# Preparing a graph kernel's two slot loops: features before the overflow selection, one table load fewer, weights built inside the loop

**Trace summary.** The page is one execution under the profiler, slowest core; times in us unless marked ns, Lnnn a source line. Parts: engine busy times, 40 slices in busy tenths (PEclk is TensorE's granted clock), DMA queues, the critical chain, the costliest instruction groups (busy, mean ns, idle before and its releaser), DMA issues.

```text
span 487.1 us, 8601 instructions; the slowest of 8 cores (483.7 to 487.1 us)
## 1 busy us (share of the span) xinstructions
PE 360.3 (74%) x2799; PEld 312.0 (64%) x2799; DVE 353.7 (73%) x1216; ACT 275.9 (57%) x736; POOL 200.2 (41%) x177
## 2 busy tenths in 40 slices
PE   1624274586466999685956499998789986599997
PEld 1424131475445899583546399997589975499996
DVE  3878778789989987868999828985989546842211
ACT  4632394897236865275854944436577539666432
POOL 6012123621453995422766111312389743672110
PEclk9965555699569999896777789999999999689999
DMA  6384000001002110000000000005321000000001
GB/s 136 90 230 133 2 0 1 0 7 44 0 1 80 66 55 5 6 1 0 1 0 1 1 1 2 0 2 151 95 66 66 3 5 0 1 2 1 1 1 43
DMA packets 20874, 15.85 MB, mean 33 GB/s; under 512 B 3984, under 2 KB 17936, under 8 KB 20816
## 3 DMA queue, kind: packets, MB, share of 16 engines
q1 hardware_dynamic: 20816, 15.16, 11.2%
HBM read 13.97 MB, written 1.18 MB: 31 GB/s over the span
## 4 chain that ended last, share of the span: by engine, by line
PE 50%; DVE 24%; ACT 8%; issue 5%; DVEq 4%; DMA 4%; SPq 3%; POOL 1%; ACTq 0%
PE n_bank_d L2007 7%; PE n_bank_d L2200 4%; PE n_bank_d L2201 4%; PE n_bank_d L2202 4%; PE n_bank_b L1984 4%; PE n_bank_c L1984 3%; PE n_bank_c L2202 3%; PE n_bank_c L2201 2%; PE n_bank_c L2200 2%; DMA all_W<-in_L_gnn_W 2%; PE n_bank_d L2014 2%; PE n_bank_a L2027 2%; DMA v_spread<-slot_rows 2%; PE n_bank_b L2327 2%; DVE n_bank_a L1431 2%
## 5 line engine op out<-in xcount | busy, mean ns | idle before, releaser
L563 POOL TENSOR_TENSOR v_prstd<-v_pvar,all_neg_half 128x8 f32<-128x8 f32 x22 | 38.8, 1762 | 41.9 <-DVE v_pvar L1427 41.9
L655 POOL TENSOR_TENSOR v_fT_low<-v_fT_whole,v_fT 128x256 fp32r<-128x256 f32 (+1 forms) x26 | 20.6, 793 | 72.4 <-ACT v_fT L833 72.4
L557 POOL TENSOR_TENSOR v_diag<-v_value,all_ident 128x512 f32<-128x512 f32 x40 | 41.2, 1049 | 3.1 <-PE n_bank_d L2014 3.1
L1838 DVE TENSOR_TENSOR v_sd_low<-v_sd_whole,v_sd 128x512 fp32r<-128x512 f32 x16 | 13.5, 846 | 39.0 <-ACT v_sd L818 39.0
L885 ACT ACTIVATE v_msg<-n_bank_a 128x512 f32<-128x512 f32 x44 | 25.3, 592 | 26.7 <-PE n_bank_a L2027 22.7
L2007 PE MATMUL n_bank_d<-v_diag,v_msg 128*128 128x128 f32 x320 | 39.8, 278 | 0.0
L2200 PE MATMUL n_bank_c<-all_l_w,v_fT 128*128 128x256 f32 x112 | 39.7, 354 | 0.0
L2007 PEld LDWEIGHTS n_bank_d<-v_diag,v_msg 128*128 128x128 f32 x320 | 37.6, 192 | 0.4
L2202 PE MATMUL n_bank_c<-all_l_w,v_fT_low 128*128 128x256 f32 x112 | 32.7, 292 | 0.0
L2201 PE MATMUL n_bank_c<-v_l_w_low,v_fT 128*128 128x256 f32 x112 | 32.6, 291 | 0.0
L1431 DVE SCALAR_TENSOR_TENSOR n_bank_a<-n_bank_b,v_prstd,all_bc_L_gnn_g 128x128 f32<-128x128 f32 x96 | 26.0, 351 | 3.8 <-POOL v_prstd L563 3.3
(11 more groups left out here) (387 smaller groups left out, 1272.6 us busy)
## 6 DMA issues: line engine op xcount, KB each, us to landing
v_spread<-slot_rows SPq DMA_DIRECT2D x20, 256.0 KB, 3.1
v_adj<-in_adj SPq DMA_DIRECT2D x8, 256.0 KB, 5.4
v_adj_l<-in_adj SPq DMA_DIRECT2D x8, 256.0 KB, 4.2
v_ring<-in_x SPq DMA_DIRECT2D x2, 512.0 KB, 7.7
out_x<-v_xout SPq DMA_DIRECT2D x8, 128.0 KB, 1.9
v_wu<-in_L_gnn_wu SPq DMA_DIRECT2D x4, 192.0 KB, 2.9
v_spread<-over_rows SPq DMA_DIRECT2D x2, 256.0 KB, 3.0
all_W<-in_L_gnn_W SPq DMA_DIRECT2D x2, 128.0 KB, 9.2
```

The lines of the kernel that those rows point to most:

```text
L557: nc.gpsimd.tensor_tensor(diag[step % 2][:, some], value[:, some, rank:rank + 1].broadcast_to((P, HALF, D)), ident[:].rearrange("p (a d) - ...
L563: nc.gpsimd.tensor_tensor(prstd[:, step % 2], pvar[:], minus_half, ALU.pow).then_inc(sem["prstd_ready"], 1)
L655: return nc.gpsimd.tensor_tensor(low, whole, high, ALU.subtract)
```

**Timings so far.**

| what | value |
|---|---|
| time, median of 3 runs | 491.73 us (490.44 to 493.18) |
| the profiled execution's own time | 488.83 us |
| its span on the slowest core | 487.1 us (cores 483.7 to 487.1) |
| busy: TensorE, VectorE, ScalarE, GpSimd | 74%, 73%, 57%, 41% of the span |
| loop 0, first step statistics to the last gather, about | 150 to 200 us |
| loop 1, the same, about | 346 to 394 us |
| granted TensorE clock 127.90 to 135.60 us (TensorE busy 0.00 us) | 0.50 |
| granted TensorE clock 135.60 to 150.30 us | 0.75 |
| granted TensorE clock 150.30 to 200.00 us | 1.00 |
| granted TensorE clock 324.00 to 346.00 us | 1.00 |
| a ScalarE table load | 1.28 us |

**Task.**

```python
# layer 0: degree-normalised graph convolution, then elu.   layer 1: attention in hyperbolic space.
# layer 2:
m_j = h @ W1[:D];  m_i = h @ W1[D:]
pre = m_j[:, None] + m_i[:, :, None] + b1          # a message for every pair of nodes
msg = gelu(layernorm(pre, g1, be1))
agg = einsum('bijo,bij->bio', msg, adj)            # only pairs with adj != 0 count
x   = x + layernorm(concat([h, agg]) @ W2 + b2, g2, be2)
# layer 3: four graph layers with tanh, on l2-normalised rows and columns of adj
```

**Modification.**

- VectorE: `normalise_nodes` goes ahead of `select_overflow`; `layer0_variance` goes behind everything else at the end of the first mixed stage; `weigh_overflow` leaves the mixed stages, and its eight instructions are issued in steps 7 and 8 of the loop.
- TensorE: turning the features becomes a function of its own, `turn_nodes`, ahead of the last item of layer 3; matmuls whose result nobody reads (28 and 6) stand around `turn_biases`; the clearing of `bank_d` goes behind the first step of the loop, and the turned biases stand in `bank_d`, not `bank_c`.
- ScalarE: the table load for gelu takes the place of the one for exp and tanh, and the later load goes; `keep_nodes` is split off; `keep_biases` goes behind the squares of step 0.
- GpSimd: `layer1_rstd` goes from the mixed stage to step 0 of loop 0.

```diff
@@ GpSimd
                 for step in range(LEAST):
                     pool_step(step)
+                    if step == 0 and g + 1 < GROUPS:
+                        layer1_rstd(g + 1)
...
-                if l0:
-                    layer1_rstd(z_)
@@ ScalarE
-            def start_slots(a):
+            def keep_nodes(a):
                 for i in range(2):
                     act.wait_ge(sem["h2_turned"], a * 2 + i + 1)
                     nc.scalar.activation(hT2[...], bank_b[...], ACT.Relu).then_inc(sem["h2_kept"], 1)
-                if a == 0:
-                    keep_biases()
+
+            def start_slots(a):
...
                 message_squares(a, 0)
+                if a == 0:
+                    keep_biases()
...
                 if l1:
-                    act.preload_act_table_set(EXP_TABLES)
+                    act.preload_act_table_set(GELU_TABLES)
...
-                    keep_items(range(INDEX_ITEM, L3_ITEMS))
-                if l1:
-                    act.preload_act_table_set(GELU_TABLES)
+                    keep_items(range(INDEX_ITEM, L3_ITEMS - 1 if l1 else L3_ITEMS))
+                if l1:
+                    keep_nodes(a)
+                    if l3:
+                        keep_items(range(L3_ITEMS - 1, L3_ITEMS))
                     start_slots(a)
@@ VectorE
-            def weigh_overflow():
-                for u in range(UNITS):
+            def weigh_overflow(some):
+                for u in some:
                     ins = v.tensor_scalar(over_weight[:, u], every_node[:], over_node[:, u:u + 1], over_value[:, u:u + 1],
                                           ALU.is_equal, ALU.mult)
-                ins.then_inc(sem["over_weighed"], 1)
+                if some.stop == UNITS:
+                    ins.then_inc(sem["over_weighed"], 1)
...
                         normalise(step - 1, 1)
+                    if step == 8:
+                        weigh_overflow(range(4, 6))
                     variances(step)
                     if picks:
                         dve.wait_ge(sem["gathered"], (gathers + step) * 2 + 2)
                         pick(g, step + 2)
+                    if step == 7:
+                        weigh_overflow(range(0, 4))
+                    if step == 8:
+                        weigh_overflow(range(6, UNITS))
...
                 if l1:
+                    normalise_nodes(a)
                     select_overflow(a)
-                    normalise_nodes(a)
                     pick(a, 0)
-                if l0:
-                    layer0_variance(z_)
...
                 if l1:
                     pick(a, 1)
-                    weigh_overflow()
+                if l0:
+                    layer0_variance(z_)
@@ TensorE, slots
-                for b in range(2):
-                    nc.tensor.matmul(bank_d[:, b]..., zero16[:], zeros, start=True, stop=False, ...)
+                def clear_sums():
+                    if g == 0:
+                        pe.wait_ge(sem["bias_kept"], 1)
+                    for b in range(2):
+                        nc.tensor.matmul(bank_d[:, b]..., zero16[:], zeros, start=True, stop=False, ...)
...
                 for step in range(BASE):
                     pe_step(step)
+                    if step == 0:
+                        clear_sums()
...
+            def stay_warm(times):
+                for _ in range(times):
+                    nc.tensor.matmul(bank_c[:, 0, 0:P], ident[:], ident[:], start=True, stop=True)
+
             def turn_biases():
+                stay_warm(28)
                 pe.wait_ge(sem["bias_split"], 1)
...
                 ins.then_inc(sem["bias_turned"], 1)
+                stay_warm(6)
...
-                def start_slots():
+                def turn_nodes():
+                    pe.wait_ge(sem["index_kept"], a + 1)
                     for half_ in range(2):
                         pe.wait_ge(sem["normed_ready"], a * 2 + half_ + 1)
                         for u in range(half_ * HALF, (half_ + 1) * HALF):
                             ins = nc.tensor.transpose(ps_m[0][:, u], normed[:, u], ident[:])
                         ins.then_inc(sem["h2_turned"], 1)
+
+                def start_slots():
...
-                        if first and b == 2:
-                            pe.wait_ge(sem["bias_kept"], 1)
...
-                    l3_items(range(INDEX_ITEM, L3_ITEMS))
-                if l1:
+                    l3_items(range(INDEX_ITEM, L3_ITEMS - 1 if l1 else L3_ITEMS))
+                if l1:
+                    turn_nodes()
+                    if l3:
+                        l3_items(range(L3_ITEMS - 1, L3_ITEMS))
                     start_slots()
```

More of the change, by code:

```diff
@@ L982, in keep_biases @@
                     ins = nc.scalar.activation(keep["l3_bias"][0:BIAS_ROWS, :, k],
-                                               bank_c[0:BIAS_ROWS].rearrange("p c (l n) -> p (c l) n", l=2), ACT.Copy)
+                                               bank_d[0:BIAS_ROWS].rearrange("p c (l n) -> p (c l) n", l=2), ACT.Copy)
                 ins.then_inc(sem["bias_kept"], 1)
@@ L2020, in slots @@
                 done = g * STEPS
-                for b in range(2):
-                    nc.tensor.matmul(bank_d[:, b].rearrange("p (a d) -> p a d", a=HALF), zero16[:], zeros, start=True, stop=False, skip_group_check=True)
+                def clear_sums():
+                    if g == 0:
+                        pe.wait_ge(sem["bias_kept"], 1)
+                    for b in range(2):
+                        nc.tensor.matmul(bank_d[:, b].rearrange("p (a d) -> p a d", a=HALF), zero16[:], zeros, start=True, stop=False, skip_group_check=True)
                 def shift(step, half_):
@@ L2153, in fold_biases @@
                 pe.wait_ge(sem["w1_ready"], 1)
+            def stay_warm(times):
+                for _ in range(times):
+                    nc.tensor.matmul(bank_c[:, 0, 0:P], ident[:], ident[:], start=True, stop=True)
             def turn_biases():
+                stay_warm(28)
                 pe.wait_ge(sem["bias_split"], 1)
                 for i in range(8):
-                    ins = nc.tensor.matmul(bank_c[0:BIAS_ROWS, i // 4, i % 4 * D:(i % 4 + 1) * D], bias_part[:, i], ident16[:],
+                    ins = nc.tensor.matmul(bank_d[0:BIAS_ROWS, i // 4, i % 4 * D:(i % 4 + 1) * D], bias_part[:, i], ident16[:],
                                            start=True, stop=True)
                 ins.then_inc(sem["bias_turned"], 1)
+                stay_warm(6)
             def mix(a=None, z_=None, g=None):
```

**Predicted.** VectorE was taken as the longest chain ahead of both loops, with ScalarE's squares the next limit ahead of loop 1. Gains of 3.9 + 1.2 = 5.1 us, less 0.4, gave 487.0 us, between 484.6 and 489.6.

**Effect.** Faster: a run takes 1.5% less time than it did.

The kernel after takes 484.61 us (median of 4 runs, 482.12 to 486.26) against 492.10 us before (4 runs, 490.44 to 493.18): a ratio of 0.9849, with an interval of 0.9807 to 0.9891. Its profiled execution took 485.32 us. The cores' spans went from 485.4 us in the mean of eight (483.7 to 487.1) to 480.0 us (477.0 to 483.6).

A forecast was written before the change was run, and what follows sets the result against it.

The forecast's parts named there:

- Features sooner, 3.9 us ahead of loop 0: Ahead of loop 0: VectorE's shortened chain of 10.7 us starts statistics near 146.3 us instead of 150.27, 3.9 us sooner.
- The weights, 2.67 us out of the path: Ahead of loop 0: the overflow weights leave VectorE's chain, giving 2.67 us of the 3.9 us forecast there.
- No price for the weights in steps 7 and 8: In the loop: weights at about 0.31 us each fit VectorE's idle 1.59 and 0.91 us around step 8.
- The stretch ahead of loop 1, 1.2 us: Ahead of loop 1: without weights, ScalarE's squares, done at 345.69 us, become the limit against variance at 346.87; gain 1.2 us.
- ScalarE's bias copies, 0.4 us taken off: ScalarE's bias copies take 1.93 us, into an idle of 1.99 us; 0.4 us is deducted from the gain for them.
- The unread matmuls as filler without effect: Ahead of the biases: 28 matmuls at 0.23 us each take 6.4 us and fit TensorE's idle 7.86 us.
- The rival, a fall of the clock inside loop 0: Unread matmuls lower TensorE's clock in loop 0; four losses of 1.9 us give about 494.5 us; chance of slower 0.05.

**Why the prediction was right in its range, and wrong in its sum.**

The forecast was 487.0 us, between 484.6 and 489.6; 484.61 us was measured, a gain of 7.5 us where 4.7 were forecast. That the range held, by 0.01 us, is luck: the largest term of the sum, 3.9 us ahead of loop 0, gave 0.8, and a gain of 3.3 us in the last steps of loop 0, which no term named, made up for it.

**The outcome has two main causes, the new order of the work and the unread matmuls.** The new order is worth 4.4 us: without the 34 unread matmuls the kernel took 486.99 us against 491.35 before. The unread matmuls are worth the rest, about 2.6 us on top of that order (the ratio falls from 0.9902 to 0.9849; the intervals overlap, so this size is uncertain) and 4.4 us alone (486.91 us with 28 of them added to the kernel before). They do not do it by warming TensorE. The kernel before has, on all eight cores, 1.9 to 2.6 us ahead of loop 0's overflow sums (those of step 8, done behind the branch that follows the ten fixed steps) in which TensorE waits for nothing that the profile shows, and then sums in which the granted clock is at 0.50 for a part (0.61 to 0.68 in the mean). Without the 34 matmuls all eight cores of the new order show it too; with them none does. With 28 matmuls more at TensorE's very start, where they leave it cold ahead of loop 0 (granted clock 0.50 from 127 to 137 us), the gap was gone as well, the last steps of loop 0 fell from 18.7 to 14.3 us and the kernel took 488.75 us against 491.81. So the reading that fits all runs is that it counts where the loop's instructions lie in TensorE's stream. Loop 1 of the kernel before fits it as well: the same work behind a branch of the same kind, at another place in the stream, shows no gap on any core.

Why the place should matter is only argued. The gap stands two matmuls behind the branch at the end of the ten fixed steps. The DMA queues that carry instructions were at work around its start (core 0 of the kernel before, 196.40 to 198.90 us in 40 slices; the gap begins at 197.54 us, and three packets came near 197.1, 197.3 and 198.2 us):

```profile
DMA  0000000000090040000000000000500000000000
...
q8 instruction: 1, 0.02, 4.0%
q14 instruction: 2, 0.02, 2.5%
```

But core 0 of the kernel after, without a gap there, has the same three packets between 195 and 197 us, so they explain nothing by themselves, and the trace doesn't say whose instructions they were. The Trainium skill, "Runtime: NRT & Kernel Launch", section "Instruction fetch mechanics", says that an engine's instructions are loaded in fixed blocks ahead of use, and that a taken branch to a block that isn't there waits for a DMA. By that rule added instructions shift the branch against the blocks, and a gap can come and go without any change of the work; that it came and went so agrees, but no run shows a block, and two matmuls behind the branch run before the gap.

Point by point:

- **Features sooner, 3.9 us ahead of loop 0: this step failed.** The stretch gave 0.8 us. The sum of VectorE's durations left out two things, a collision and, in the next point, register loads. GpSimd's addition to the nodes starts when the features are ready, which is now during the selection, and the mask of the selection waited for it: 2.35 us instead of 0.28. With the addition held back until the first pick the mask took 0.28 us again; on the slowest core VectorE then waited 1.43 us for ScalarE's parts, and the stretch shortened by 0.6 us only in the mean. The kernel before had shown the same pair: an instruction of VectorE on 8 elements took 5.06 us at 121.50 us, beside 5.05 us of GpSimd's weight split. The Trainium skill, "SBUF — State Buffer", section "Who interferes with whom", says that a VectorE instruction with two inputs in SBUF contends with a GpSimd instruction that reads SBUF, and that the order of issue decides which of the two is blocked; the rows agree, since the addition began 0.14 us ahead of the mask and the mask ended 0.14 us after it.
- **The weights, 2.67 us out of the path: only 0.7 us ahead of loop 0.** They had hidden the loads of the slot counts into VectorE's registers; without them those stand as 1.69 us of their own. With the weights put back the gap went, and the stretch grew by just 0.7 us.
- **No price for the weights in steps 7 and 8: right.** Idle time of 0.30 and 0.28 us is left around them, and on cores where the clock did not fall the ten steps took 40.1 us with the weights in the loop and 40.1 us with them put back ahead of it.
- **The stretch ahead of loop 1, 1.2 us: right in mechanism, sized low.** It gave 1.7 us in the kernel after and 2.2 us without the unread matmuls. ScalarE's squares became the limit as said. The DMA of the index rows held the pick on the slowest core, 9.7 us after the node variance (10.0 us before); on core 0, where it came after 8.2 us, the earlier features and the saved table load could help as well.
- **ScalarE's bias copies, 0.4 us taken off: not needed.** On the slowest core the squares behind the copies began at 149.12 us, 0.06 us after the gather that they need, and on the one core of the kernel after without a fall of the clock in loop 0's ten steps these took 40.1 us, against 40.0 to 40.8 before.
- **The unread matmuls as filler without effect: failed.** The 28 took 7.91 us, not the 6.4 forecast from matmuls of another type. They have no effect ahead of loop 0 (17.1 us with them and without), and a large one 60 us later.
- **The rival, a fall of the clock inside loop 0:** it came, in the first steps on seven of eight cores, and the ten steps grew by 1.1 us in the mean, far from the four losses of 1.9 us that a slower kernel would have taken (the 3.45 us that this price was taken against are 3.62 us in the row, so one such loss is nearer 1.8 us). The unread matmuls are not its cause: without them it came on five cores in these steps. In exchange the fall at the start of loop 1, on all eight cores before, is gone (-0.9 us), and half the cores have one in its last steps (+1.3 us), the same four on which TensorE stands 2.12 to 2.23 us for nothing that the profile shows behind loop 1's branch. What sets these falls was not tested.

**What to carry to other kernels.**

A time in which an engine waits for nothing that the profile shows, on all cores and next to a branch, is a quantity to test by itself: shift the instruction stream with some instructions that do nothing, at a place where they cannot matter otherwise, before believing any story about the work around it. The test tells such gaps apart: another one, 2.17 us ahead of a matmul of layer 3 (at 263.61 us on core 0 of the kernel before), stood on all cores of every kernel here, with the stream shifted or not. When work leaves an engine's chain, ask what it had been hiding (here register loads), and which neighbour's work now falls on which instruction (here GpSimd's addition on the selection); a sum of durations is a bound, not a forecast. And a change that bundles filler with a new order needs the filler run alone.

**What was not expected of the hardware.**

- 28 matmuls whose result nobody reads, at the start of a kernel of 490 us, made it 3.1 us quicker, by taking away, 190 us later, a gap of 1.9 to 2.6 us on all eight cores and the slow sums behind it on seven.
- One VectorE instruction on 112 elements a partition lasted 2.35 us instead of 0.28 beside a GpSimd addition.
- Two slot counts cost VectorE 1.69 us from SBUF to registers where nothing hides them.
